# Last layer of a four-layer kernel in another order: blocks of two batches and two shared chunks, second products half a block later, gate steps placed anew

## The chip, the cores and the metric

The kernel is one program on one core of a Trainium2 chip. The metric is the device time of one execution in microseconds (us); lower is better. Three executions of the kernel before took 826.56, 825.09 and 825.10 us, median 825.1 us.

The engines of a core run side by side and meet only at semaphores: TensorE (PE in the profile, its weight loads PEld), VectorE (DVE), ScalarE (ACT), GpSimd (POOL) and SyncE (SP), which issues nearly all DMAs here.

## The reference

Four layers, each added to its input. Activations are 32 batches of 128 rows and 128 features, in float32.

```python
x = x + L0(x, ...)   # 8 experts and one shared network, each silu(x@Wg) * (x@Wu) @ Wd
x = x + L1(x, ...)   # gelu(x@fc1) @ (shared fc2 | an expert of each batch)
x = x + L2(x, ...)   # x @ W[cat of the batch] + b
x = x + L3(x, ...)   # the last layer, below

def _L3_cond_ref(hidden_states, type_label, Wi0, Wi1, Wo, sWi0, sWi1, sWo, g0, g1):
    share_out = gelu(h @ sWi0) * (h @ sWi1) @ sWo          # hidden width 512
    expert_out = gelu(h @ Wi0[label]) * (h @ Wi1[label]) @ Wo[label]   # one of 5 experts for each batch
    gate_in = concat([expert_out[:, 0], share_out[:, 0]])  # row 0 of each batch
    weights = softmax(relu(gate_in @ g0) @ g1)
    return expert_out * w0 + share_out * w1
```

## The kernel before

Everything is kept transposed: a column is a row of the reference, a tile has 128 features on the partitions and 512 columns, which are the four batches of a group. There are 8 groups (g = 0 to 7); two of them make a pair p. Layers 0 to 2 end at about 648 us of the span, layer 3 fills the rest. The change touches layer 3 alone.

Two kinds of matmul do layer 3. The **expert path** works batch by batch in plain float32, because each batch has its own weights: `expert_in(g, j)` makes, for batch j, 4 products of 128x128 into a bank of psG and 4 into a bank of psU, and `expert_down(g, j)` makes 4 products from the hidden tile into psY1. In the profile each of these instructions is two records (x8 for four). The **shared path** works on the whole group, one chunk c of 128 hidden features at a time, with values split into a rounded upper part (hi) and a rest (lo): `shared_in(g, half, c)` makes 3 matmuls of 128x512 into psG and 3 into psU, `shared_down(g, c)` 3 into psY0.

A slot is one group: 8 steps, k = 0 to 7. Before, even steps are batches and even steps always use psG0 and psU0; odd steps are chunks and use psG1 and psU1. TensorE's order in a slot is written out by hand (`l3_slot`, L977): at an even step `expert_in` of batch k/2, then `expert_down` of the batch before it; at an odd step `shared_in` of chunk (k-1)/2, then `shared_down` of the chunk before it. What a step leaves in psG and psU is worked on by the two other engines, each with its own written order over the same k:

- ScalarE: gelu of psG into act (L444). Then, at even steps, the upper part of a shared hidden chunk (`shared_hi`, L423, into xhi). Also the copies of psY1 and psY0 into SBUF (`expert_out` L435, `shared_out` L429), the upper part of the next group's input (L412), and one tanh for the gate (L458).
- VectorE: act times psU into hid (L742, semaphore mul3). Then, at even steps, the rest of a shared hidden chunk (`shared_lo`, recorded at L481, into xlo, semaphore slo). Also the gate's small steps and the mix of the two paths.

`shared_down(g, c)` waits for semaphore slo to reach 4g+c+1, that is for `shared_lo(g, c)`:

```python
pe.wait_ge(slo, 4 * g + (c + 1))
...
mm = three(psY[0][:, :], wset(1, 0, 2, c), wset(1, 1, 2, c), shid(c, 0), shid(c, 1), c == 0, c == FC - 1)
```

The gate of a pair runs while the next pair is computed. `gate_columns` (VectorE, L641 and L643) takes column 0 of each batch from both outputs, `gate_hidden` (TensorE, L955 and L956) multiplies by g0, `gate_relu`, `gate_logits` (TensorE, L962), `gate_max`, the tanh, `gate_weights`, and then `mix_shared` (L687) and `mix_expert` (L698). For each of them a pair (half, k) gives its place: before, `gate_columns` stands on VectorE behind the work of step 6 of the first slot, and `gate_hidden` on TensorE in the same step 6, behind `expert_down` of batch 2.

Slot 0 also holds the rest of layers 1 and 2 (`rest_of_l1`). The weights of a batch (768 KB) go into one of four buffers eb(0) to eb(3); SyncE issues the load of the next group's batch j (`load_expert`, L239) when `expert_down` of this group's batch j is done (e_done), and `expert_in` waits for its landing (eb_in). Slots 2 to 5 are a loop of two rounds, slots 0, 1, 6 and 7 are written out.

Of the kernel before, what the change touches and what calls it, by code (L numbers as in the profile page):

```python
# [51 lines left out]
GATE_STEPS = 12  # L52

# [8 lines left out]
def build_kernel(nc, xt, fside, sgate, idx, wsets, fc1_t, fc1_b, fc2_t, ex_t, tab1, W2, b2,  # L62
                 w3, g0, g1, out):
    with ExitStack() as ctx:
# [254 lines left out]
        def _(sc):  # L319
# [99 lines left out]
            def shared_hi(g, c):  # L419

                sc.wait_ge(mul3, 8 * g + (2 * c + 2))
                reach(sc, d_done, 4 * g + (c - 3 + TL0))
                sc.activation(shid(c, 0), hid[:, (2 * c + 1) % 4, :], ACT.Copy).then_inc(shi, 1)  # L423
# [14 lines left out]
            def l3_slot(g, half, first=False, last=False, mix=None):  # L438

                for k in range(8):  # L440
# [4 lines left out]
                    if k % 2 == 0 and (not first or k >= 2):  # L445
                        shared_hi(*((g, k // 2 - 1) if k else (g - 1, FC - 1)))
                    if k == 1 and not first:
                        expert_out(g - 1)
                    if k == 1 and mix is not None:
                        gate_tanh(mix)  # L450
                    if k == 2 and not first:
                        shared_out(g - 1)
                    if k == 4 and not last:
# [8 lines left out]
            with sc.Fori(1, NPAIR - 1) as p:  # L462
                l3_slot(2 * p, 0)
                l3_slot(2 * p + 1, 1, mix=p - 1)
            l3_slot(NG - 2, 0)
            l3_slot(NG - 1, 1, last=True, mix=NPAIR - 2)
# [12 lines left out]
        def _(ve):  # L479
# [221 lines left out]
            def mix(p, half, k):  # L701
                if (half, k) == (0, 6):
                    gate_columns(p)
                if (half, k) == (0, 7):
                    gate_relu(p)
                if (half, k) == (1, 0):
                    gate_max(p)
                if (half, k) == (1, 2):
                    gate_weights(p)
                    mix_shared(p, 0)  # L710
# [16 lines left out]
            def shared_lo(g, c):  # L727
                ve.wait_ge(shi, 4 * g + (c + 1))
                split_lo(shid(c, 1), hid[:, (2 * c + 1) % 4, :], shid(c, 0), slo)

            def l3_slot(g, half, p=None, first=False):
                for k in range(8):
# [3 lines left out]
                    if k % 2 == 0:  # L736

                        reach(ve, e_done, 4 * g + (k // 2 - 1))
                    else:

                        reach(ve, slo, 4 * g + (k // 2 - 1))
                    ve.tensor_tensor(hid[:, k % 4, :], act[:, k % 2, :], psU[k % 2][:, :], ALU.mult).then_inc(mul3, 1)  # L742
                    if k % 2 == 0 and (not first or k >= 2):
                        shared_lo(*((g, k // 2 - 1) if k else (g - 1, FC - 1)))
# [4 lines left out]
                    if k == 5 and not (isinstance(g, int) and g == NG - 1):  # L749
# [12 lines left out]
            shared_lo(NG - 1, FC - 1)  # L762
# [25 lines left out]
        def _(pe):  # L788
# [287 lines left out]
```

## Time and profile before

| | |
|---|---|
| time, median of 3 | 825.1 us (825.09 to 826.56) |
| the profiled execution | 826.43 us, span 824.6 us |
| PE | 810.2 us busy (98%), 4114 instructions |
| PEld | 689.3 us (84%) |
| DVE | 582.0 us (71%) |
| ACT | 442.0 us (54%) |
| DMA | 41.81 MB, mean 51 GB/s |

Busy time of PE says that a record was open, and the records of matmuls overlap: one of 128x512 lasts 0.39 us while the next starts 0.23 us behind it. So what a stretch of TensorE costs is read from one start to the next, not from the durations. A wait shows as idle time before a record, and because of the same overlap an idle time in the rows is shorter than what was lost.

### The profile page before, as it was taken

What the parts mean: (1) busy time and instruction counts of PE and PEld (TensorE: products, weight loads), DVE (VectorE), ACT (ScalarE), POOL (GpSimd) and SP (SyncE); (2) the same over time, 40 slices, a digit from 0 to 9 for tenths busy, and PEclk for the clock granted to TensorE, in tenths of its full rate; (3) what the DMA queues carried; (4) which work ended last, traced back from release to release, by engine and by line L of the source; (5) the groups of instructions that cost most, each with busy time, mean ns of one, the idle gap of its engine ahead of it and who ended that gap; (6) DMA issues with size and microseconds to landing.
All of it is one profiled execution on the core that took longest, in us unless ns stands there. A gap on an engine that the chain in (4) does not pass through costs nothing. (4 is left out here: it accounts for less than half of the span.)

```text
span 824.6 us, 14028 instructions
## 1 busy us (share of the span) xinstructions
PE 810.2 (98%) x4114; PEld 689.3 (84%) x4114; DVE 582.0 (71%) x1203; ACT 442.0 (54%) x790; POOL 16.8 (2%) x47
## 2 busy tenths in 40 slices
PE   9999999999999999999999999999999999999995
PEld 7888888888888888888888888888899999898984
DVE  6887777777877787778777777787733444465655
ACT  6665555555555555555555555555654334443433
POOL 1200000000000000000000000010011000000000
PEclk9999999999999999999999999999999999999997
DMA  8001001001001001000000200000401145464531
GB/s 306 2 1 39 0 1 40 1 0 41 0 0 38 1 0 39 2 1 27 12 0 1 66 0 0 1 0 0 153 14 35 29 153 174 146 202 155 180 116 51
DMA packets 15472, 41.81 MB, mean 51 GB/s; under 512 B 2658, under 2 KB 7858, under 8 KB 15282
## 3 DMA queue, kind: packets, MB, share of 16 engines
q1 hardware_dynamic: 15266, 40.91, 14.8%
q14 instruction: 47, 0.39, 0.2%
q8 instruction: 15, 0.25, 0.1%
q10 hardware_dynamic: 144, 0.26, 0.1%
HBM read 39.07 MB, written 2.10 MB: 50 GB/s over the span
## 5 line engine op out<-in xcount | busy, mean ns | idle before, releaser
L338 ACT ACTIVATE act<-psG 128x512 f32<-128x512 f32 x288 | 172.3, 598 | 244.5 <-PE psG L793 243.4
L528 DVE TENSOR_TENSOR hid<-act,psU 128x512 f32<-128x512 f32 x288 | 197.8, 687 | 123.4 <-ACT act L338 115.0
L481 DVE TENSOR_TENSOR rbuf<-hid,rbuf 128x512 fp32r<-128x512 f32 x288 | 197.3, 685 | 0.0
L344 ACT ACTIVATE rbuf<-hid 128x512 fp32r<-128x512 f32 x288 | 179.5, 623 | 2.3 <-DVE hid L528 1.8
L791 PE MATMUL psY<-rbuf 128*128 128x512 f32 x288 | 112.0, 389 | 0.0
L792 PE MATMUL psY<-rbuf 128*128 128x512 f32 x288 | 112.0, 389 | 0.0
L793 PE MATMUL psY<-rbuf 128*128 128x512 f32 x288 | 112.0, 389 | 0.0
L791 PE MATMUL psG<-xhi,rbuf 128*128 128x512 f32 x287 | 112.0, 390 | 0.0
L793 PE MATMUL psG<-xlo,rbuf 128*128 128x512 f32 x287 | 111.9, 390 | 0.0
L792 PE MATMUL psG<-xhi,rbuf 128*128 128x512 f32 x287 | 111.9, 390 | 0.0
L791 PE MATMUL psU<-xhi,rbuf 128*128 128x512 f32 x287 | 111.8, 390 | 0.0
L793 PE MATMUL psU<-xlo,rbuf 128*128 128x512 f32 x287 | 111.7, 389 | 0.0
L792 PE MATMUL psU<-xhi,rbuf 128*128 128x512 f32 x287 | 111.7, 389 | 0.0
L509 DVE SCALAR_TENSOR_TENSOR xT<-psY,gates,xT 128x128 f32<-128x128 f32 x288 | 98.9, 345 | 2.3 <-PE psY L793 2.3
L742 DVE TENSOR_TENSOR hid<-act,psU 128x512 f32<-128x512 f32 x64 | 44.0, 688 | 72.7 <-ACT act L444 33.2
L444 ACT ACTIVATE act<-psG 128x512 f32<-128x512 f32 x64 | 38.3, 598 | 98.8 <-PE psG L923 54.6
L791 PEld LDWEIGHTS psY<-rbuf 128*128 128x128 f32 x288 | 54.1, 188 | 11.3 <-issue 0.2
L792 PEld LDWEIGHTS psU<-xhi,rbuf 128*128 128x128 f32 x287 | 54.0, 188 | 11.3
L793 PEld LDWEIGHTS psY<-rbuf 128*128 128x128 f32 x288 | 54.1, 188 | 11.2
L792 PEld LDWEIGHTS psY<-rbuf 128*128 128x128 f32 x288 | 54.1, 188 | 11.2
L793 PEld LDWEIGHTS psG<-xlo,rbuf 128*128 128x128 f32 x287 | 54.0, 188 | 11.3
L792 PEld LDWEIGHTS psG<-xhi,rbuf 128*128 128x128 f32 x287 | 54.0, 188 | 11.2
(133 smaller groups left out, 901.6 us busy)
## 6 DMA issues: line engine op xcount, KB each, us to landing
raw<-in_w SPq DMA_DIRECT2D x16, 768.0 KB, 4.4
ebuf<-in_w SPq DMA_DIRECT2D x16, 768.0 KB, 4.5
raw<-in_wsets SPq DMA_DIRECT2D x9, 768.0 KB, 4.4
wcat<-in_W SPq DMA_DIRECT2D x32, 64.0 KB, 1.8
xT<-in_xt SPq DMA_DIRECT2D x7, 256.0 KB, 5.2
out_x<-h SPq DMA_DIRECT2D x6, 256.0 KB, 5.4
exT<-in_ex_t SPq DMA_DIRECT2D x1, 1024.0 KB, 9.5
raw<-in_wsets SPq DMA_DIRECT2D x2, 256.0 KB, 4.0
```

What stands on the lines that cost most here:

```text
L338: sc.activation(act[:, c % 2, :], psG[c % 2][:, :], ACT.Silu).then_inc(silu_done, 1)
L344: sc.activation(ring((s - 1) // FC % 2, k, 0), hid[:, k, :], ACT.Copy).then_inc(hi_done, 1)
L444: sc.activation(act[:, k % 2, :], psG[k % 2][:, :], ACT.Gelu_apprx_tanh).then_inc(gelu3, 1)
L481: ve.tensor_tensor(dst, value, hi.bitcast(F32), ALU.subtract).then_inc(done, 1)
L509: ve.scalar_tensor_tensor(out=xb, in0=psY[s // FC % 2][:, c * P:(c + 1) * P], scalar=gates[:, bass.ds(T - 8, 1)], in1=xb, op0=ALU.mult, op ...
L528: ve.tensor_tensor(hid[:, c, :], act[:, c % 2, :], psU[c % 2][:, :], ALU.mult).then_inc(mul_done, 1)
L742: ve.tensor_tensor(hid[:, k % 4, :], act[:, k % 2, :], psU[k % 2][:, :], ALU.mult).then_inc(mul3, 1)
L791: pe.matmul(bank_, whi, mhi, start=start, stop=False)
L792: pe.matmul(bank_, wlo, mhi, start=False, stop=False)
L793: return pe.matmul(bank_, whi, mlo, start=False, stop=stop)
```

## The change

The steps of a slot get another order. Steps 0, 1, 4 and 5 are now the four batches (`E_AT`), steps 2, 3, 6 and 7 the four chunks (`S_AT`). The banks go by the step's parity, so each path uses psG0/psU0 and psG1/psU1 in turn, and hid's four tiles are used as 0 and 1 by batches, 2 and 3 by chunks. The second products come in twos, half a block later: at step 0 `expert_down` of batches 2 and 3 of the group before, at step 2 `shared_down` of its chunks 2 and 3, at step 4 `expert_down` of batches 0 and 1, at step 6 `shared_down` of chunks 0 and 1, each time ahead of the step's own products. The number of matmuls, activations and vector operations stays what it was.

On ScalarE `shared_hi` moves to steps 3, 4, 7 and 0, on VectorE `shared_lo` to steps 4, 5, 0 and 1. The gate: `gate_columns` at step 4, `gate_relu` at 5, `gate_max` at 6, `gate_weights` at 7 of the first slot, `mix_shared(p, 0)` at step 1 of the second; `gate_hidden` at step 5 and `gate_logits` at step 6 on TensorE. The wait for the input's lower part (xslo) moves from step 0 to step 2.

```diff
+E_AT = (0, 1, 4, 5)
+S_AT = (2, 3, 6, 7)
...
@@ -442,15 +444,17 @@
                     sc.wait_ge(g3, K + 1)
                     reach(sc, mul3, K - 1)
                     sc.activation(act[:, k % 2, :], psG[k % 2][:, :], ACT.Gelu_apprx_tanh).then_inc(gelu3, 1)
-                    if k % 2 == 0 and (not first or k >= 2):
-                        shared_hi(*((g, k // 2 - 1) if k else (g - 1, FC - 1)))
+                    if k == 0 and not first:
+                        shared_hi(g - 1, FC - 1)
+                    if k in (3, 4, 7):
+                        shared_hi(g, (3, 4, 7).index(k))
                     if k == 1 and not first:
                         expert_out(g - 1)
-                    if k == 1 and mix is not None:
+                    if k == 7 and mix is not None:
                         gate_tanh(mix)
-                    if k == 2 and not first:
+                    if k == 3 and not first:
                         shared_out(g - 1)
-                    if k == 4 and not last:
+                    if k == 5 and not last:
                         split_x3(g + 1, 1 - half)
...
             def mix(p, half, k):
+                if (half, k) == (0, 4):
+                    gate_columns(p)
+                if (half, k) == (0, 5):
+                    gate_relu(p)
                 if (half, k) == (0, 6):
-                    gate_columns(p)
+                    gate_max(p)
                 if (half, k) == (0, 7):
-                    gate_relu(p)
-                if (half, k) == (1, 0):
-                    gate_max(p)
-                if (half, k) == (1, 2):
                     gate_weights(p)
+                if (half, k) == (1, 1):
                     mix_shared(p, 0)
                 if (half, k) == (1, 3):
                     mix_shared(p, 1)
...
-                        reach(ve, e_done, 4 * g + (k // 2 - 1))
+                    if k in E_AT:
+                        reach(ve, e_done, 4 * g + (E_AT.index(k) - 1))
                     else:
-
-                        reach(ve, slo, 4 * g + (k // 2 - 1))
+                        reach(ve, slo, 4 * g + (S_AT.index(k) - 1))
                     ve.tensor_tensor(hid[:, k % 4, :], act[:, k % 2, :], psU[k % 2][:, :], ALU.mult).then_inc(mul3, 1)
-                    if k % 2 == 0 and (not first or k >= 2):
-                        shared_lo(*((g, k // 2 - 1) if k else (g - 1, FC - 1)))
+                    if k < 2 and not first:
+                        shared_lo(g - 1, k + 2)
+                    if k in (4, 5):
+                        shared_lo(g, k - 4)
                     if first:
                         rest_of_l1(k)
                     if p is not None:
                         mix(p, half, k)
-                    if k == 5 and not (isinstance(g, int) and g == NG - 1):
+                    if k == 6 and not (isinstance(g, int) and g == NG - 1):
                         x3_lo(g + 1, 1 - half)
...
 
                 pe.wait_ge(eb_in[j], 16 * g + 16)
                 xb = xT[:, bass.ds(g * GT + j * P, P)]
+                k = E_AT[j]
                 for bank_, w, free, done in ((psG, 0, gelu3, g3), (psU, 1, mul3, u3)):
-                    reach(pe, free, 8 * g + (2 * j - 1))
+                    reach(pe, free, 8 * g + (k - 1))
                     for c in range(FC):
                         at = w * F + c * P
-                        mm = pe.matmul(bank_[0][:, c * P:(c + 1) * P], eb(j)[:, at:at + P], xb, start=True, stop=True)
+                        mm = pe.matmul(bank_[k % 2][:, c * P:(c + 1) * P], eb(j)[:, at:at + P], xb, start=True, stop=True)
                     mm.then_inc(done, 1)
 
             def shared_in(g, half, c):
                 for bank_, q, free, done in ((psG, 0, gelu3, g3), (psU, 1, mul3, u3)):
-                    reach(pe, free, 8 * g + 2 * c)
-                    three(bank_[1][:, :], wset(1, 0, q, c), wset(1, 1, q, c), xs_hi[:, half, :], xs_lo[:, half, :],
+                    reach(pe, free, 8 * g + (S_AT[c] - 1))
+                    three(bank_[c % 2][:, :], wset(1, 0, q, c), wset(1, 1, q, c), xs_hi[:, half, :], xs_lo[:, half, :],
                           True, True).then_inc(done, 1)
...
             def gate_hidden(p):
@@ -964,26 +971,34 @@
                 mm.then_inc(gate_pe, 1)
 
             def mix(p, half, k):
+                if (half, k) == (0, 5):
+                    gate_hidden(p)
                 if (half, k) == (0, 6):
-                    gate_hidden(p)
-                if (half, k) == (1, 0):
...
             def l3_slot(g, half, p=None, first=False):
 
                 for k in range(8):
-                    if k == 0:
+                    if k == 0 and not first:
+                        expert_down(g - 1, 2)
+                        expert_down(g - 1, 3)
+                    if k == 4 and not first:
+                        expert_down(g, 0)
+                        expert_down(g, 1)
+                    if k == 2:
                         pe.wait_ge(xslo, g + 1)
-                    if k % 2 == 0:
-                        expert_in(g, k // 2)
                         if not first:
-                            expert_down(*((g, k // 2 - 1) if k else (g - 1, GB - 1)))
+                            shared_down(g - 1, 2)
+                            shared_down(g - 1, 3)
+                    if k == 6:
+                        shared_down(g, 0)
+                        shared_down(g, 1)
+                    if k in E_AT:
+                        expert_in(g, E_AT.index(k))
                     else:
-                        shared_in(g, half, k // 2)
+                        shared_in(g, half, S_AT.index(k))
                     if first:
                         rest_of_l1(k)
-                    if k % 2 == 1 and (not first or k >= 3):
-                        shared_down(*((g, k // 2 - 1) if k >= 3 else (g - 1, FC - 1)))
                     if p is not None:
                         mix(p, half, k)
...
 
                     l2(NG - 1, 1, NPAIR)
                     expert_down(0, 0)
-                if k == 6:
+                if k == 5:
                     expert_down(0, 1)
-                    expert_down(0, 2)
...
             p = NPAIR - 1
-            expert_down(NG - 1, GB - 1)
-            shared_down(NG - 1, FC - 1)
+            expert_down(NG - 1, 2)
+            expert_down(NG - 1, 3)
+            shared_down(NG - 1, 2)
+            shared_down(NG - 1, 3)
             gate_hidden(p)
             gate_logits(p)
```

TensorE in the second half of slot 6, where a gate is worked on. Names: hid is the expert path's hidden tile, xhi and xlo are the shared path's hidden parts, xs_hi and xs_lo its input. Before, from the last matmul of `shared_down` in step 5 to `shared_in` of step 7:

```order
L793 MATMUL psY0<-xlo,rbuf 128x512
L923 MATMUL psG0<-xT,ebuf 128x128 [waits gelu3,eb_in3]
L923 MATMUL psG0<-xT,ebuf 128x128 x3
L923 MATMUL psU0<-xT,ebuf 128x128 [waits mul3]
L923 MATMUL psU0<-xT,ebuf 128x128 x3
L948 MATMUL psY1<-hid,ebuf 128x128 [waits mul3]
L948 MATMUL psY1<-hid,ebuf 128x128 x3
L955 MATMUL psX1<-gS,g0s 128x8 [waits gate_dve]
L956 MATMUL psX1<-gE,g0s 128x8
L791 MATMUL psG1<-xs_hi,rbuf 128x512 [waits gelu3]
L792 MATMUL psG1<-xs_hi,rbuf 128x512
L793 MATMUL psG1<-xs_lo,rbuf 128x512
```

Now, from `expert_in` of batch 3 (step 5) to `shared_in` of step 6:

```order
L930 MATMUL psG1<-xT,ebuf 128x128 [waits gelu3,eb_in3]
L930 MATMUL psG1<-xT,ebuf 128x128 x3
L930 MATMUL psU1<-xT,ebuf 128x128 [waits mul3]
L930 MATMUL psU1<-xT,ebuf 128x128 x3
L962 MATMUL psX1<-gS,g0s 128x8 [waits gate_dve]
L963 MATMUL psX1<-gE,g0s 128x8
L797 MATMUL psY0<-xhi,rbuf 128x512 [waits s_out,slo]
L798 MATMUL psY0<-xhi,rbuf 128x512
L799 MATMUL psY0<-xlo,rbuf 128x512
L797 MATMUL psY0<-xhi,rbuf 128x512 [waits slo]
L798 MATMUL psY0<-xhi,rbuf 128x512
L799 MATMUL psY0<-xlo,rbuf 128x512
```

The gate's product stood between `expert_down` and `shared_in`; it now stands directly behind `expert_in`. Behind it come two `shared_down` in a row, each with its own wait for slo, where there was one in each step.

VectorE in the same slot, steps 4 to 6. Before:

```order
L742 TENSOR_TENSOR hid<-act,psU 128x512 [waits e_done,u3,gelu3]
L481 TENSOR_TENSOR xlo<-hid,xhi 128x512 [waits shi]
L742 TENSOR_TENSOR hid<-act,psU 128x512 [waits slo,u3,gelu3]
L481 TENSOR_TENSOR xs_lo<-xT,xs_hi 128x512 [waits xshi]
L742 TENSOR_TENSOR hid<-act,psU 128x512 [waits e_done,u3,gelu3]
L481 TENSOR_TENSOR xlo<-hid,xhi 128x512 [waits shi]
L641 COPY gS<-w 128x8 [waits s_out]
L643 COPY gE<-h 128x8 [waits e_out]
```

Now, the same steps:

```order
L745 TENSOR_TENSOR hid<-act,psU 128x512 [waits e_done,u3,gelu3]
L485 TENSOR_TENSOR xlo<-hid,xhi 128x512 [waits shi]
L645 COPY gS<-w 128x8 [waits s_out]
L647 COPY gE<-h 128x8 [waits e_out]
L745 TENSOR_TENSOR hid<-act,psU 128x512 [waits e_done,u3,gelu3]
L485 TENSOR_TENSOR xlo<-hid,xhi 128x512 [waits shi]
L651 TENSOR_SCALAR ghid<-psX 128x8 [waits gate_pe]
L745 TENSOR_TENSOR hid<-act,psU 128x512 [waits slo,u3,gelu3]
L655 COPY glog<-psX 128x16 [waits gate_pe]
L658 TENSOR_TENSOR gmax<-glog 128x8 [waits gate_dve]
L660 TENSOR_TENSOR gdiff<-glog,gmax 128x16 [waits gate_dve]
L485 TENSOR_TENSOR xs_lo<-xT,xs_hi 128x512 [waits xshi]
```

Each product into hid (L742 before, L745 now) of a batch step is now followed by a `shared_lo` (xlo); steps 2, 3, 6 and 7 have none. The second `shared_lo` of a half stands behind the product of step 5, which waits for psU of step 5 (u3).

VectorE in slot 7, its steps 0 to 2, where the same holds for chunks 2 and 3 of group 6. Before:

```order
L742 TENSOR_TENSOR hid<-act,psU 128x512 [waits e_done,u3,gelu3]
L481 TENSOR_TENSOR xlo<-hid,xhi 128x512 [waits shi]
L651 COPY glog<-psX 128x16 [waits gate_pe]
L654 TENSOR_TENSOR gmax<-glog 128x8 [waits gate_dve]
L656 TENSOR_TENSOR gdiff<-glog,gmax 128x16 [waits gate_dve]
L742 TENSOR_TENSOR hid<-act,psU 128x512 [waits slo,u3,gelu3]
L742 TENSOR_TENSOR hid<-act,psU 128x512 [waits e_done,u3,gelu3]
L481 TENSOR_TENSOR xlo<-hid,xhi 128x512 [waits shi]
```

Now:

```order
L745 TENSOR_TENSOR hid<-act,psU 128x512 [waits u3,e_done,gelu3,gate_dve]
L485 TENSOR_TENSOR xlo<-hid,xhi 128x512 [waits shi]
L745 TENSOR_TENSOR hid<-act,psU 128x512 [waits e_done,u3,gelu3]
L485 TENSOR_TENSOR xlo<-hid,xhi 128x512 [waits shi]
L691 SCALAR_TENSOR_TENSOR w<-w,gw,xT 128x128 x4
L745 TENSOR_TENSOR hid<-act,psU 128x512 [waits slo,u3,gelu3] x2
```

There was one `shared_lo` (of chunk 3) at step 0; there are now two, and the second, that of chunk 3, stands behind the product of step 1.

## Rows read from the trace of the kernel before

**Rows 1.** The page: busy us of each engine (share) and instructions.

```profile
PE 810.2 (98%) x4114; PEld 689.3 (84%) x4114; DVE 582.0 (71%) x1203; ACT 442.0 (54%) x790; POOL 16.8 (2%) x47
```

**Rows 2.** Busy time by stretch: us, engines, granted clock, DMA share, GB/s.

```profile
740.00:760.00 20.00, 19.30 (x138) 17.68 (x137) 9.19 (x23) 7.90 (x16) 0.00 (x0) 1.00 0.43 153
...
800.00:824.00 24.00, 14.39 (x91) 12.47 (x89) 15.60 (x54) 8.51 (x19) 0.00 (x0) 0.82 0.12 44
```

**Rows 3.** Waits from 620 to 824: us in total, times, longest.

```profile
PE psX L955 <- DVE gE L643: 3.1, 4, 1.0
...
PE psY L791 <- DVE xlo L481: 0.9, 1, 0.9
```

**Rows 4.** TensorE in order, slot 1: start, us, line, operation, count, idle before.

```profile
670.83 0.40 PE L791 MATMUL psY<-xhi,rbuf 128*128 128x512 f32 x1
...
671.53 1.05 PE L923 MATMUL psG<-xT,raw 128*128 128x128 f32 x8
672.42 1.06 PE L923 MATMUL psU<-xT,raw 128*128 128x128 f32 x8
673.31 1.06 PE L948 MATMUL psY<-hid,ebuf 128*128 128x128 f32 x8
...
674.44 0.39 PE L792 MATMUL psG<-xs_hi,rbuf 128*128 128x512 f32 x1
```

**Rows 5.** VectorE in the same stretch.

```profile
673.57 0.69 DVE L742 TENSOR_TENSOR hid<-act,psU 128x512 f32<-128x512 f32 x1 [1.80 <-PE psU L923]
674.17 0.69 DVE L481 TENSOR_TENSOR xlo<-hid,xhi 128x512 fp32r<-128x512 f32 x1
```

**Rows 6.** All engines at the end of slot 7.

```profile
810.05 0.39 PE L791 MATMUL psY<-xhi,rbuf 128*128 128x512 f32 x1
...
811.96 0.69 DVE L481 TENSOR_TENSOR xlo<-hid,xhi 128x512 fp32r<-128x512 f32 x1
812.70 0.19 PEld L791 LDWEIGHTS psY<-xhi,rbuf 128*128 128x128 f32 x1 [1.09 <-DVE xlo L481]
812.70 0.50 PE L791 MATMUL psY<-xhi,rbuf 128*128 128x512 f32 x1 [0.90 <-DVE xlo L481]
...
813.03 0.39 PE L792 MATMUL psY<-xhi,rbuf 128*128 128x512 f32 x1
```

**Rows 7.** TensorE around the two gate products, slots 6 and 7.

```profile
786.80 1.06 PE L948 MATMUL psY<-hid,ebuf 128*128 128x128 f32 x8
788.56 0.39 PE L955 MATMUL psX<-gS,g0s 128*128 128x8 f32 x2 [0.70 <-DVE gE L643]
...
789.34 0.40 PE L792 MATMUL psG<-xs_hi,rbuf 128*128 128x512 f32 x1
...
792.99 1.06 PE L948 MATMUL psY<-hid,ebuf 128*128 128x128 f32 x8
...
794.57 0.39 PE L792 MATMUL psG<-xs_hi,rbuf 128*128 128x512 f32 x1
```

**Rows 8.** TensorE in slot 0, steps 4 and 5.

```profile
662.51 1.06 PE L948 MATMUL psY<-hid,raw 128*128 128x128 f32 x8
...
664.57 0.40 PE L793 MATMUL psU<-xs_lo,rbuf 128*128 128x512 f32 x1
...
665.39 0.40 PE L792 MATMUL psY<-xhi,rbuf 128*128 128x512 f32 x1
```

**Rows 9.** VectorE in the same steps.

```profile
663.70 0.69 DVE L742 TENSOR_TENSOR hid<-act,psU 128x512 f32<-128x512 f32 x1 [3.24 <-PE psY L948]
```

**Rows 10.** SyncE in order, a pair apart.

```profile
738.43 5.13 SPq L239 DMA_DIRECT2D raw<-in_w  x2
...
778.47 5.13 SPq L239 DMA_DIRECT2D raw<-in_w  x2
```

**Rows 11.** DMA issues of layer 3: size, median us to landing.

```profile
ebuf<-in_w SPq DMA_DIRECT2D x14, 768.0 KB, 4.5
```

**Rows 12.** DMA issues from 0 to 20 us, all queues loaded.

```profile
raw<-in_wsets SPq DMA_DIRECT2D x2, 768.0 KB, 7.2
```

More of the change, by code:

```diff
@@ L419, in shared_hi @@
             def shared_hi(g, c):
-                sc.wait_ge(mul3, 8 * g + (2 * c + 2))
+                sc.wait_ge(mul3, 8 * g + (S_AT[c] + 1))
                 reach(sc, d_done, 4 * g + (c - 3 + TL0))
-                sc.activation(shid(c, 0), hid[:, (2 * c + 1) % 4, :], ACT.Copy).then_inc(shi, 1)
+                sc.activation(shid(c, 0), hid[:, 2 + c % 2, :], ACT.Copy).then_inc(shi, 1)
             def shared_out(g):
@@ L462, in _ @@
             with sc.Fori(1, NPAIR - 1) as p:
[L463 to L466, printed above, removed]
+                l3_slot(2 * p, 0, mix=p - 1)
+                l3_slot(2 * p + 1, 1)
+            l3_slot(NG - 2, 0, mix=NPAIR - 2)
+            l3_slot(NG - 1, 1, last=True)
             shared_hi(NG - 1, FC - 1)
@@ L728, in shared_lo @@
                 ve.wait_ge(shi, 4 * g + (c + 1))
-                split_lo(shid(c, 1), hid[:, (2 * c + 1) % 4, :], shid(c, 0), slo)
+                split_lo(shid(c, 1), hid[:, 2 + c % 2, :], shid(c, 0), slo)
             def l3_slot(g, half, p=None, first=False):
@@ L761, in _ @@
             p = NPAIR - 1
-            shared_lo(NG - 1, FC - 1)
+            shared_lo(NG - 1, 2)
+            shared_lo(NG - 1, 3)
             gate_columns(p)
@@ L941, in expert_down @@
             def expert_down(g, j):
-                pe.wait_ge(mul3, 8 * g + (2 * j + 1))
+                pe.wait_ge(mul3, 8 * g + (E_AT[j] + 1))
                 if j == 0:
@@ L948, in expert_down @@
                     mm = pe.matmul(psY[1][:, j * P:(j + 1) * P], eb(j)[:, at:at + P],
-                                   hid[:, 2 * j % 4, c * P:(c + 1) * P], start=c == 0, stop=c == FC - 1)
+                                   hid[:, j % 2, c * P:(c + 1) * P], start=c == 0, stop=c == FC - 1)
                 mm.then_inc(e_done, 1)
@@ L974, in l3_slot @@
                 for k in range(8):
-                    if k == 0:
+                    if k == 0 and not first:
[5 more added lines that the diff above has]
+                    if k == 2:
                         pe.wait_ge(xslo, g + 1)
-                    if k % 2 == 0:
-                        expert_in(g, k // 2)
                         if not first:
-                            expert_down(*((g, k // 2 - 1) if k else (g - 1, GB - 1)))
+                            shared_down(g - 1, 2)
[5 more added lines that the diff above has]
+                        expert_in(g, E_AT.index(k))
                     else:
-                        shared_in(g, half, k // 2)
+                        shared_in(g, half, S_AT.index(k))
                     if first:
                         rest_of_l1(k)
-                    if k % 2 == 1 and (not first or k >= 3):
-                        shared_down(*((g, k // 2 - 1) if k >= 3 else (g - 1, FC - 1)))
                     if p is not None:
```

## The prediction

> **What bounds the kernel now.** I read four views in this order.
>
> First the page: TensorE is busy 98% of the span [rows 1]. The busy times by stretch say where it is not: a stretch of 20 us in layer 3 has 19.30 us of PE at a granted clock of 1.00, only the last one falls to 0.82, behind the matmuls [rows 2]. VectorE has 9.19 and ScalarE 7.90 of those 20 us, so neither can be the bound by its amount of work; they matter only by when they deliver.
>
> Then the waits. From 620 us on TensorE waits for somebody in two rows: four times for the gate's columns, 3.1 us together, and once for the rest of a shared hidden chunk, 0.9 us [rows 3]. All else that it does is back to back.
>
> Then its records in order, to see what one thing costs from start to start. Four expert products (x8) take 0.89 us (671.53 to 672.42 to 673.31). A shared_down is 0.70 us (670.83 to 671.53), so a shared_in, twice as many matmuls, is 1.40 us. From expert_down's start to the second matmul of the shared_in behind it are 1.13 us, which is 0.89 + 0.23 with 0.01 over [rows 4]. So going from one path to the other costs nothing today, and a step pair is 3 x 0.89 + 9 x 0.233 = 4.77 us, a slot 19.07 us. Control: SyncE's loads stand 40.04 us apart from pair to pair [rows 10], two slots are 38.15, and the remaining 1.9 us are what one gate adds to TensorE (below).
>
> Last, how fast a product gets back to TensorE. I call T the moment at which TensorE is through with the psU products of a batch and would start the next thing; here T = 673.31. VectorE starts the product into hid at 673.57, T + 0.26, and the next vector operation at 674.17, 0.60 later [rows 5]. From the start of a rest (L481) to the shared_down that waits for it are 0.74 us, 811.96 to 812.70 [rows 6]. So a shared_down whose rest stands on VectorE behind the product of that same batch can start at T + 0.26 + 0.60 + 0.74 = T + 1.60 at the earliest.
>
> **What the change does, part by part.** The instructions are the same in number and kind, so the sum is one of waits: those that go, those that come.
>
> *Fewer changes of path.* 8 in a slot become 4. By the row above one costs 0.01 us at most; 32 fewer are 0 to 0.3 us. I take 0.
>
> *The new waits.* At step 6 TensorE goes from expert_in of batch 3 (end T) into shared_down of chunk 0, then of chunk 1. Chunk 0's rest stands behind the product of step 4, which is one expert_in (1.78 us) earlier: ready at T - 1.78 + 1.60 = T - 0.18, in time, with a narrow margin. Chunk 1's rest stands on VectorE behind the product of step 5, and that product waits for the very psU that ends at T: ready at T + 1.60. TensorE is there at T + 0.70. It stands still for 0.90 us, and the first matmul after a wait takes 0.33 us to the next (812.70 to 813.03 [rows 6]) where 0.23 is usual: 1.00 us lost. Queued behind the waiting matmul is all the rest of the slot, and no engine can catch that up, because TensorE is the bound. At step 2 it is the same once more: chunk 3's rest stands behind the product of step 1, and two shared_down stand directly behind expert_in of step 1. Before, each shared_down had an expert_in, an expert_down and a shared_in between the product and itself, some 4 us, which is why the rows of the waits show just one such wait.
>
> How many: step 2 in slots 1 to 7 is 7. Step 6 in slots 1 to 7 is 7 more, of which the first slots of three pairs (2, 4 and 6) have gate_hidden between expert_in and the first shared_down. In slot 0 it is another way to the same: expert_down of batch 1 stands between expert_in of batch 3 and the shared_down, and the product of step 5 must wait for it, since it overwrites the tile of hid that this expert_down reads. Such a product starts 0.30 us behind the expert_down it waits for (662.51 + 0.89 = 663.40 [rows 8], 663.70 [rows 9]). So the product starts at T + 0.89 + 0.30, its rest is ready at T + 1.19 + 1.34 = T + 2.53, and TensorE is there at T + 0.89 + 0.70 = T + 1.59: 0.94 idle, again about 1.0 lost. With that one, 15 waits: 12 uncovered, 3 covered.
>
> Price of gate_hidden: gate_logits, which waits for nothing, makes the way from expert_down's start to the second shared_in matmul 1.58 us (792.99 to 794.57) instead of 1.13, so four such records cost 0.45 us [rows 7]. With 0.45 us ahead of the shared_down the wait is 0.45 us and the loss 0.55.
>
> Sum of what comes: 12 x 1.00 + 3 x 0.55 = 13.65 us. Bounds of one loss: 0.90 if the slow first matmul doesn't come, 1.17 by the nearest row that shows a whole one, the wait at the end of slot 7: from 810.05, behind 0.70 + 0.89 us of work, TensorE should go on at 811.64, goes on at 812.70, and loses 0.10 more [rows 6]. That one has another cause (a mix ahead of the rest), so I stay with 1.00, to which the steps of its own add up. For the 15 losses the ends are 12 x 0.90 + 3 x 0.45 = 12.2 and 12 x 1.17 + 3 x 0.72 = 16.2.
>
> One rule of the Trainium skill bears on the price. "TensorE: Matmul & The Clock Gate", in the section on the array's architecture (engine queue depths), says that TensorE's queue can take a weight load ahead of matmuls that are still under way, while matmuls keep their order. If the weights of the waiting product were loaded during the wait, the 0.10 us of its slow first matmul would be saved, and the sum of what comes would be 12.15 us. The row speaks against it: the weight load of the waiting product starts at 812.70, at the same time as its matmul, after 1.09 us idle [rows 6], so the wait holds the load as well.
>
> *The gate.* Before, gate_hidden waits for columns that VectorE takes at the end of the same step: 786.80 to 789.34 is 2.54 us, 1.13 without a gate, 0.45 for the work, so 0.96 us are lost [rows 7], three times (the fourth wait of the row is behind the last slot and stays): 2.9 us go. Now the columns are taken at step 4 and gate_hidden comes one expert_in later. What it might still wait (a tenth of a us) is covered by the wait of chunk 1 behind it. gate_relu, gate_max, the tanh, gate_weights and the mixes stand on VectorE and ScalarE behind the piece that TensorE waits for, not ahead of it, in every step that counts; VectorE's half-empty slots hold them. If one came ahead it would cost its length, 0.17 to 1.1 us, three times.
>
> *Slot 0.* One shared_down waits there today: 664.57 to 665.39 is 0.82 where 0.46 is usual, 0.36 us [rows 8], because its rest stands behind the product at 663.70 that waited for expert_down [rows 9]. This wait goes, and the one counted above for slot 0 takes its place: 0.36 us less here.
>
> *The end.* Slot 7 ends with shared_in; call its end T too (before, 810.05). VectorE does the product, a mix, then the rests: the first starts at T + 1.91 as before (811.96), the second 0.60 later. Before, shared_down, expert_down, wait to T + 2.65, shared_down: 1.16 us lost. Now two expert_down (1.78), wait to T + 2.65, two shared_down, whose second finds its rest ready: 0.87 + 0.10 = 0.97 us lost. A gain of 0.19.
>
> *Loads of the weights.* SyncE now gets its releases in twos. From expert_down of batches 0 and 1 to expert_in of the next group are two expert_in, two shared_down, two shared_in and two expert_down, 3.56 + 1.40 + 2.80 + 1.78 = 9.5 us, plus a wait of about 1. One load takes 4.5 us [rows 11]. Two at once were never seen in layer 3; 7.2 us with every queue loaded is the dearest row [rows 12]. Both fit, so I take 0.
>
> **The sum.** 13.65 - 2.88 - 0.36 - 0.19 = +10.2 us. The profiled execution took 826.4 us, its span 824.6; a profile of the changed kernel should take 836.6 with a span of 834.8. The median of the runs stands 1.3 us under the profiled one, so I predict 825.1 + 10.2 = 835.3 us. By the bounds of the loss (12.2 to 16.2), and a few tenths for the rest, 833.5 to 838.
>
> **The rivals.**
>
> *The waits don't come or are far shorter* (5%). Then only the gains count: 825.1 - 3.4 = 821.7, faster. The mechanism would be that VectorE gets the second rest done before TensorE has finished the first shared_down, within 0.70 us of T. For it: TensorE shows almost no wait for a rest now, and VectorE has over half its time free. Against it: the rest stands behind a product that can't start before T, and the three durations of its way are measured. It decides below 0.29 us for one loss (3.4 us of gains over 12 waits, the three covered ones gone); half of my price would give 827.8, still slower. To losses of just about that size I give 2%, a result within 0.2%, 823.4 to 826.8, which is about what a measurement of this kernel can tell from no change.
>
> *The pair of loads comes too late* (3%). If the two shared one load's rate and each ran as slowly as the dearest row [rows 12], the second would land at 14.4 us and not at about 11, some 3 us late, in 13 half slots: +40, 874 us. For it: twice the demand at once. Against it: DMA engines are busy 0.43 of the time in such a stretch, at 153 GB/s [rows 2].
>
> *The clock falls in the pauses* (3%). Two pauses of 0.9 us in every slot might bring the granted clock from 2.4 to 1.2 GHz for a part of it. If a tenth of layer 3's 8 x 19.07 = 153 us ran at half rate, +15: 850 us. Against it: pauses of that length at the gate leave 1.00 [rows 2], and behind the 1.06 us pause at 811.64 the matmuls come at full rate again. Only the long end of the kernel shows 0.82.
>
> **How the numbers follow.** The forecast has 87%: 835.3, range 833.5 to 838. The rivals above it hold 6%, those below 7%. My range goes a little further, to 831.5 for waits shorter than my chain and to 839 for longer ones. Faster 5%, the same 2%, slower 93%.
>
> **What would show it.** In the profile after: a row of PE psY waiting for DVE xlo, 16 times with the one at the end, most with 0.73 us idle (0.90 less the overlap of the records, 0.40 - 0.23), three with about 0.3, some 10 us in all; that row wrong in number means my reading of the order is wrong, wrong in length the chain of 1.60. The wait for gE only once, behind the last slot, about 1 us. Loads 42.6 us apart from pair to pair (38.15 + 0.90 for the gate's work + 3.55). The clock at 1.00 up to 800 us. DVE and ACT busy as before. If expert_in waits for eb_in, the second rival is right; if no shared_down waits, the first.

## The result, and the profile after

The changed kernel takes 837.13 us (median of 4 runs, 836.89 to 837.54), the kernel before 825.69 (4 runs, 825.09 to 826.56). The ratio is 1.014, with a 95% interval of 1.0128 to 1.0153: slower by 11.4 us, where +10.2 (835.3) was forecast. The profiled executions took 826.43 and 837.05 us, their spans 824.6 and 835.2.

The first part of the page of the changed kernel:

```profile
PE 813.6 (97%) x4114; PEld 688.2 (82%) x4114; DVE 582.0 (70%) x1203; ACT 441.7 (53%) x790; POOL 16.8 (2%) x47
```

TensorE's share fell from 98% to 97% while its instructions stayed 4114 [rows 1]; DVE and ACT have the same busy time. The work is the same, and the waits are not. TensorE's waits from 620 us on (total us, times, longest), which answer to [rows 3]:

```profile
PE psY L797 <- DVE xlo L485: 10.6, 16, 1.0
...
PE psX L962 <- DVE gE L647: 1.0, 1, 1.0
```

The wait for the gate's columns is left once, behind the last slot. The wait for a rest of the shared path (DVE xlo), once before, now comes 16 times: twelve times with 0.70 to 0.82 us idle, once with 1.01, and three times with 0.21 or 0.22, where the forecast had about 0.3. One of them in slot 1, from TensorE's records in order; this answers to [rows 4]:

```profile
674.90 1.06 PE L930 MATMUL psU<-xT,raw 128*128 128x128 f32 x8
675.72 0.47 PE L797 MATMUL psY<-xhi,rbuf 128*128 128x512 f32 x1
676.03 0.39 PE L798 MATMUL psY<-xhi,rbuf 128*128 128x512 f32 x1
...
677.40 0.50 PE L797 MATMUL psY<-xhi,rbuf 128*128 128x512 f32 x1 [0.75 <-DVE xlo L485]
677.74 0.39 PE L798 MATMUL psY<-xhi,rbuf 128*128 128x512 f32 x1
```

and VectorE's two records beside it, as in [rows 5], with ScalarE's record of the upper part that this rest needs (673.81 us):

```profile
673.81 0.62 ACT L425 ACTIVATE xhi<-hid 128x512 fp32r<-128x512 f32 x1
...
676.05 0.69 DVE L745 TENSOR_TENSOR hid<-act,psU 128x512 f32<-128x512 f32 x1 [0.50 <-ACT act L446]
676.66 0.68 DVE L485 TENSOR_TENSOR xlo<-hid,xhi 128x512 fp32r<-128x512 f32 x1
```

TensorE is through with psU at T = 674.90 + 0.89 = 675.79. VectorE starts the product at T + 0.26 and the rest 0.61 later; the upper part was ready at 674.43, long before. TensorE goes on with the second shared_down at 677.40, T + 1.61. Its second matmul stands at 677.74 where without a wait it would be at 676.72, so 1.02 us are lost, although the row's idle time says 0.75.

A half slot is four steps, 0 to 3 or 4 to 7. Its length can be read off the starts of the two expert_down (x16) at the head of each:

```profile
670.44 1.95 PE L955 MATMUL psY<-hid,ebuf 128*128 128x128 f32 x16
...
681.00 1.95 PE L955 MATMUL psY<-hid,raw 128*128 128x128 f32 x16
```

10.56 us. The same steps without a wait are 9.54 us (half of the 19.07 that follow from [rows 4]). And the second half of slot 2, which holds a gate's products, with both halves of slot 3:

```profile
702.12 1.95 PE L955 MATMUL psY<-hid,raw 128*128 128x128 f32 x16
...
713.22 1.95 PE L955 MATMUL psY<-hid,ebuf 128*128 128x128 f32 x16
...
723.78 1.95 PE L955 MATMUL psY<-hid,raw 128*128 128x128 f32 x16
...
734.45 0.72 PE L955 MATMUL psY<-hid,ebuf 128*128 128x128 f32 x5
```

11.10, 10.56 and 10.67 us. Loads (SyncE's issues, [rows 10]) are 42.88 us apart from pair to pair, where 42.6 was forecast and 40.04 stood before:

```profile
725.01 1.57 SPq L241 DMA_DIRECT2D raw<-in_w  x2
...
767.89 1.57 SPq L241 DMA_DIRECT2D raw<-in_w  x2
```

Where the time went is told best by the stretch from the first matmul of layer 3 to the gate's first copy behind the last slot (gS). I use it below for all kernels, since it leaves out the start of the kernel, which varies by itself (last section): 648.31 to 814.33 before, 166.02 us; 648.12 to 825.35 after, 177.23 us; +11.21.

### The profile page after: what moved, and what is told of

Its sections match the earlier page's. It is cut to its first block and busy times, and to the rows that moved or that the text cites. A ratio compares the mean times of both kernels' runs of the same rounds, so it can differ in the third digit from the quotient of the medians.

```text
span 835.2 us, 14035 instructions
## 1 busy us (share of the span) xinstructions
PE 813.6 (97%) x4114; PEld 688.2 (82%) x4114; DVE 582.0 (70%) x1203; ACT 441.7 (53%) x790; POOL 16.8 (2%) x47
## 5 line engine op out<-in xcount | busy, mean ns | idle before, releaser
L745 DVE TENSOR_TENSOR hid<-act,psU 128x512 f32<-128x512 f32 x64 | 44.0, 688 | 83.8 <-ACT act L446 38.4
L797 PEld LDWEIGHTS psY<-rbuf 128*128 128x128 f32 x288 | 54.1, 188 | 11.3 <-issue 0.2
L799 PEld LDWEIGHTS psY<-rbuf 128*128 128x128 f32 x288 | 54.1, 188 | 11.3
L799 PEld LDWEIGHTS psG<-xlo,rbuf 128*128 128x128 f32 x287 | 54.0, 188 | 11.3
L799 PEld LDWEIGHTS psU<-xlo,rbuf 128*128 128x128 f32 x287 | 54.0, 188 | 11.3
L797 PEld LDWEIGHTS psU<-xhi,rbuf 128*128 128x128 f32 x287 | 54.0, 188 | 11.2
L797 PEld LDWEIGHTS psG<-xhi,rbuf 128*128 128x128 f32 x287 | 54.0, 188 | 11.2
```

The source lines that it names most:

```text
L797: pe.matmul(bank_, whi, mhi, start=start, stop=False)
L799: return pe.matmul(bank_, whi, mlo, start=False, stop=stop)
```

## The experiments

Seven of them change the order of a few instructions of layer 3, one does one instruction twice. Each is built on the changed kernel, except for the gate alone and the gate alone with the end, which are built on the kernel before. "Stretch" is the one just defined, from one profiled execution each.

| kernel | median us | before, same chip | stretch us |
|---|---|---|---|
| before | 825.69 | | 166.02 |
| changed | 837.13 | 825.69 | 177.23 |
| second shared_down later | 822.39 | 825.99 | 163.24 |
| gate alone | 821.70 | 825.99 | 163.14 |
| later at step 2 only | 828.95 | 825.99 | 170.04 |
| rest twice | 847.58 | 825.99 | 188.37 |
| later, and the end | 822.06 | 826.25 | 162.29 |
| gate alone, and the end | 823.06 | 826.25 | 162.85 |
| gate product later | 821.92 | 826.25 | 161.86 |
| cover away | 837.86 | 826.25 | 178.56 |

### The second shared_down later

```diff
                         if not first:
                             shared_down(g - 1, 2)
-                            shared_down(g - 1, 3)
+                    if k == 3 and not first:
+                        shared_down(g - 1, 3)
                     if k == 6:
                         shared_down(g, 0)
+                    if k == 7:
                         shared_down(g, 1)
```

> The changed kernel, but the second shared_down of each two stands one shared_in later on TensorE (step 2: chunk 2, step 3: chunk 3 of the group before; step 6: chunk 0, step 7: chunk 1). Everything else, the blocks of two, the banks, the gate, is kept. My theory (each second shared_down waits for a rest that can be ready 1.60 us after the end of expert_in at the earliest): TensorE now comes at 2.10 us, so all 15 waits go, 12 x 1.00 + 3 x 0.55 = 13.65 us and the few tenths by which they were longer; 837.1 - 14.2 = about 823, some 3 us below the kernel before. Rival A (the blocks themselves cost, by their paired weight loads or by a bank used twice in a row for one path): the waits go but the time stays above 826. Rival B (TensorE's waits only mirror another engine that is late by then): the waits reappear before the next instruction and the time stays at about 837.

Measured: 822.39 us (821.72 to 823.88), ratio to before 0.996 (0.9946 to 0.9973). The stretch is 13.99 us shorter than the changed kernel's, 14.2 were expected. TensorE's waits:

```profile
PE psX L962 <- DVE gE L647: 1.0, 1, 1.0
...
PE psY L797 <- DVE xlo L485: 0.7, 1, 0.7
```

The 15 waits are gone, the two that are left stand at the end of the last slot and behind it. The blocks, the banks and the paired loads are all still there, and the stretch is 2.78 us shorter than before the change. So they are not the reason for the 11 us; what is left for them is at most the 0.65 us worked out below. TensorE's half slots (starts of the two expert_down):

```profile
677.56 1.95 PE L955 MATMUL psY<-hid,raw 128*128 128x128 f32 x16
...
687.10 1.95 PE L955 MATMUL psY<-hid,ebuf 128*128 128x128 f32 x16
...
696.68 1.95 PE L955 MATMUL psY<-hid,raw 128*128 128x128 f32 x16
...
707.30 0.94 PE L955 MATMUL psY<-hid,ebuf 128*128 128x128 f32 x7
```

9.54, 9.58, and 10.62 with a gate. The gate alone (next run) has twice as many changes between the paths, and besides the waits of slot 0 and of the end that cost it 0.36 + 0.19 us more by the forecast. Yet its stretch is 0.10 us shorter. So halving the path changes gains nothing that can be seen, as the rows of before said, and some 0.65 us were given back. A later run (the gate product later) finds 0.43 of them; where the other 0.2 us are was not tried.

### The gate alone

```diff
-                if (half, k) == (0, 6):
+                if (half, k) == (0, 4):
                     gate_columns(p)
```

in VectorE's order of the kernel before.

> The kernel before with one line changed: VectorE takes the gate's columns at step 4 of the first slot and not at step 6. TensorE's gate_hidden stays at step 6. My theory: the wait for them (0.96 us lost, three times) goes, and nothing else changes: 2.9 us less than before, 822.8 beside 825.7. Rival (the wait is short because VectorE's steps 4 to 6 are then late, or something else holds TensorE there): less than 1 us.

Measured: 821.70 us (821.60 to 822.52), ratio 0.9946 (0.9933 to 0.996); the stretch 163.14 us, 2.88 less than before. TensorE around gate_hidden, to be held against [rows 7]:

```profile
705.21 1.06 PE L948 MATMUL psY<-hid,ebuf 128*128 128x128 f32 x8
706.10 0.29 PE L955 MATMUL psX<-gS,g0s 128*128 128x8 f32 x2
...
706.78 0.40 PE L792 MATMUL psG<-xs_hi,rbuf 128*128 128x512 f32 x1
```

From expert_down's start to the second matmul of shared_in are 1.57 us, where 2.54 stood. The one line is worth its 0.96 us three times. The median fell by 4.3 us, more than the stretch. In the profiled executions layer 3 begins 1.52 us sooner (646.79 us of the span, 648.31 before), ahead of all that was edited; the last section has more on it. That this start makes up the rest of the median's fall is not shown, since only one execution of each kernel has a trace.

### Later at step 2 only

```diff
                         if not first:
                             shared_down(g - 1, 2)
-                            shared_down(g - 1, 3)
+                    if k == 3 and not first:
+                        shared_down(g - 1, 3)
```

> As the run with every second shared_down later, but only at steps 2 and 3; at step 6 the two stand together as in the changed kernel. Theory: 7 waits of 1.00 (to 1.05) us go, 8 stay: 837.1 - 7.2 = 829.9. Rival (the two waits of a slot are one delay that moves: without the first, the second grows): much less than 7 us.

Measured: 828.95 us (828.31 to 829.98); the stretch is 7.19 us shorter than the changed kernel's. The wait row:

```profile
PE psY L797 <- DVE xlo L485: 5.3, 9, 0.8
```

9 waits for 16. The longest that is left is 0.8 us, so they did not grow. The waits of step 2 and of step 6 are independent of each other, and the seven that went are worth 1.03 us each on average.

### The rest twice

```diff
             def shared_lo(g, c):
                 ve.wait_ge(shi, 4 * g + (c + 1))
+                if c % 2:
+                    split_lo(shid(c, 1), hid[:, 2 + c % 2, :], shid(c, 0), twice)
+                    ve.wait_ge(twice, 2 * g + (c // 2 + 1))
                 split_lo(shid(c, 1), hid[:, 2 + c % 2, :], shid(c, 0), slo)
```

> The changed kernel with one instruction more on VectorE ahead of each rest that TensorE waits for: the rest of chunks 1 and 3 is worked out twice, the second behind the end of the first. Theory (the way product, rest, shared_down is what TensorE waits for, link by link): each of the 15 waits grows by about 0.72 us (0.69 and a few hundredths), also the three covered ones, and the one at the end by 0.5: 837.1 + 11.3 = 848.4. Rival (the wait is for something else, a weight load or ScalarE's upper part, that ends near that time): less than half of that.

Measured: 847.58 us (847.03 to 847.92); the stretch is 11.14 us longer than the changed kernel's, 11.3 were expected. From TensorE's records in order, the wait in slot 1:

```profile
677.24 0.50 PE L801 MATMUL psY<-xhi,rbuf 128*128 128x512 f32 x1 [1.47 <-DVE xlo L486]
```

and the row of the waits:

```profile
PE psY L801 <- DVE xlo L486: 21.5, 17, 1.5
```

In all there are 17 waits and 21.5 us, as at the end a second shared_down waits too. In slot 1, 1.47 us idle where 0.75 stood: VectorE's 0.72 us come through whole. So what TensorE waits for is VectorE's way from the product to the rest, and not a weight load that ends near that time. The edit stands behind the wait for ScalarE's upper part and can't rule that out by itself; the records of the changed kernel do, in which this part ends at 674.43 and the rest starts at 676.66 us.

### The two at the end, and the gate product

Three more edits try what is left. First, on top of "second shared_down later" and of "gate alone", VectorE works out the last rests of slot 7 ahead of the last mix of the pair before:

```diff
-                if (half, k) == (1, 7):
+                if (half, k) == (1, 7) and not isinstance(p, int):
                     mix_expert(p, 1)
...
             shared_lo(NG - 1, 3)
+            mix_expert(p - 1, 1)
```

> The run with every second shared_down later (822.4), and besides VectorE works out the last two rests of slot 7 ahead of the last mix_expert of the pair before. Theory of the end (two rests stand behind a mix of 1.13 us, so that TensorE waits 0.97 us for the first of them): the second rest is ready 2.4 us behind the end of shared_in, when TensorE comes to it, and the wait goes: 1.0 us less, about 821.4, with no wait for xlo left in the profile. Rival (the mix then stands in the way of the gate's last steps, which are the end of the kernel): 0 or more.

> The kernel before with the gate's columns at step 4 (821.7), and the same at the end: the last rest ahead of the last mix_expert. Here the rest must wait for its upper part on ScalarE, which ends 1.60 us behind the end of shared_in, while it starts at 1.91 today: 0.3 us less, about 821.4. Rival (all of the mix's 1.13 us comes back, as it should if only VectorE's order counted): 1.0 us less or more.

Measured in the stretch: 0.95 us less on the first, 0.29 less on the second; 1.0 and 0.3 were expected. In the first no matmul waits for xlo any more, and only a weight load shows 0.2 us:

```profile
PEld psY L798 <- DVE xlo L485: 0.2, 1, 0.2
```

and VectorE's records in order show both rests (x2) done before the mix:

```profile
806.56 0.69 DVE L745 TENSOR_TENSOR hid<-act,psU 128x512 f32<-128x512 f32 x1 [1.25 <-ACT act L446]
807.17 1.47 DVE L485 TENSOR_TENSOR xlo<-hid,xhi 128x512 fp32r<-128x512 f32 x2
...
808.56 1.13 DVE L702 SCALAR_TENSOR_TENSOR h<-h,gw,w 128x128 f32<-128x128 f32 x4
```

In the second, by the records of the three engines in order, the rest follows ScalarE's upper part, which ends at 807.99 + 0.63 = 808.62, and TensorE follows the rest:

```profile
807.99 0.63 ACT L423 ACTIVATE xhi<-hid 128x512 fp32r<-128x512 f32 x1 [0.88 <-DVE hid L742]
808.65 0.69 DVE L481 TENSOR_TENSOR xlo<-hid,xhi 128x512 fp32r<-128x512 f32 x1 [0.69 <-ACT xhi L423]
...
809.40 0.50 PE L792 MATMUL psY<-xhi,rbuf 128*128 128x512 f32 x1 [0.64 <-DVE xlo L481]
```

So the same move is worth three times as much in the new order as in the old one. What TensorE waits for there is the rest of chunk 2, whose upper part ScalarE has ready at 806.92 us, before VectorE is through with the last product. In the old order it is the rest of chunk 3, of that last product itself, and it soon meets ScalarE. The medians don't show this: 822.06 against 822.39, and 823.06 against 821.70, the second the wrong way. Its layer 3 began at 648.19 us of the span, that of the gate alone at 646.79, again ahead of all that was edited.

Then gate_hidden one shared_down later, on top of the first:

```diff
-                if (half, k) == (0, 5):
-                    gate_hidden(p)
...
                     if k == 6:
                         shared_down(g, 0)
+                        if half == 0 and p is not None:
+                            gate_hidden(p)
```

> As the run with the second shared_down and the end changed, and TensorE's gate_hidden one shared_down later, at step 6 between shared_down of chunk 0 and shared_in. Theory (a gate product directly behind expert_in waits 0.08 us for its columns and makes a half slot 0.16 us longer than where it stands behind expert_down in the old order): 0.3 to 0.5 us less over three pairs. Rival (what is lost at the gate is the change between small and large matmuls, wherever it stands): 0.

Measured: 821.92 us (820.74 to 822.22), the stretch 0.43 us less than without. The half slot with the gate:

```profile
697.78 1.95 PE L956 MATMUL psY<-hid,raw 128*128 128x128 f32 x16
...
708.24 0.94 PE L956 MATMUL psY<-hid,ebuf 128*128 128x128 f32 x7
```

10.46 us where it was 10.62, and 10.46 is 9.54 and two gate products of 0.46. Directly behind expert_in the gate product does not quite find its columns ready.

### The cover away

The changed kernel with gate_hidden behind both shared_down of step 6:

```diff
-                if (half, k) == (0, 5):
-                    gate_hidden(p)
...
                         shared_down(g, 1)
+                        if half == 0 and p is not None:
+                            gate_hidden(p)
```

> The changed kernel (837.1) with one step moved: TensorE's gate_hidden stands behind the two shared_down of step 6 and no longer ahead of them. Theory (three of the 15 waits are covered by the 0.46 us of gate_hidden): these three now cost 1.02 to 1.13 and the product its 0.46 us besides, against 0.66 and 0.45 measured for the covered ones: 1.1 to 1.4 us more, 838.4. Rival (the wait's length is given by VectorE alone, whatever TensorE does meanwhile, or gate_hidden is late and lengthens it): 0, or a gain.

Measured: 837.86 us (837.20 to 838.58) beside 837.13, not resolved by the medians; the stretch is 1.33 us longer, inside the expected 1.1 to 1.4. The half slot with the gate:

```profile
702.31 1.95 PE L955 MATMUL psY<-hid,raw 128*128 128x128 f32 x16
...
709.37 0.50 PE L797 MATMUL psY<-xhi,rbuf 128*128 128x512 f32 x1 [0.82 <-DVE xlo L485]
...
713.86 0.83 PE L955 MATMUL psY<-hid,ebuf 128*128 128x128 f32 x6
```

11.55 us for 11.10, and the wait is 0.82 us idle again, where 0.21 stood. gate_hidden did fill a part of three waits, 0.45 us of each.

## Why the prediction was right, step by step

Its sum against what the rows show, with 9.54 us for a half slot that waits for nothing:

| term | forecast us | measured us |
|---|---|---|
| 12 uncovered waits | 12.00 | 8 x 1.02 + 2 x 1.13 + 1.37 + 1.05 (slot 0) = 12.84 |
| 3 covered waits | 1.65 | 0.66 + 0.67 + 0.56 = 1.89 |
| gate | -2.88 | -2.88 |
| slot 0, old wait | -0.36 | gone, -0.36 |
| end | -0.19 | -0.19 |
| sum | +10.2 | +11.3 (stretch: +11.21) |

*The new waits* were right in place, number and cause: 15 and the one at the end. The run with the second shared_down later took the 15 away, the one at step 2 only took seven of them, and the one with the rest twice made them longer by what it put between product and rest. In sum they came to 1.1 us more than forecast. Three pieces of this follow; the remaining 0.2 us are the eight plain waits, 1.02 us each where 1.00 was put, and slot 0's 1.05.

First, the chain of 1.60 us was read in slot 1, which is written out. In slot 3, inside the loop, the first product of the half starts 0.35 us behind the end of psU and not 0.26, and so does the one of step 5 (727.36 + 0.35, and 729.14 + 0.36, T being 0.89 behind the start of psU):

```profile
727.71 0.69 DVE L745 TENSOR_TENSOR hid<-act,psU 128x512 f32<-128x512 f32 x1 [1.93 <-PE psU L930]
...
729.50 0.69 DVE L745 TENSOR_TENSOR hid<-act,psU 128x512 f32<-128x512 f32 x1 [0.50 <-PE psU L930]
```

The rest and the wait move with it, to 0.82 us idle. That touched two uncovered waits and, with the same 0.1 us (in slot 2 the product starts at T + 0.36), two covered ones. It is not the loop as such: the first halves of slots 3 and 4 take 10.56 and 10.55 us, and in slot 4 the product starts at T + 0.26 again. The prediction had no row of a loop slot for the chain. The trace of before has one, in the loop: a product at 732.82 us behind a psU that ends at 732.44, 0.38 us. The 0.1 us is the term that it lacked. What makes it so was not tried.

Second, the covered wait, start by start:

```profile
706.58 1.06 PE L930 MATMUL psU<-xT,ebuf 128*128 x8
707.55 0.39 PE L962 MATMUL psX<-gS,g0s 128*128 128x8 f32 x2
...
709.18 0.50 PE L797 MATMUL psY<-xhi,rbuf 128*128 128x512 f32 x1 [0.21 <-DVE xlo L485]
709.51 0.40 PE L798 MATMUL psY<-xhi,rbuf 128*128 128x512 f32 x1
```

T is 707.47. gate_hidden starts 0.08 us late, the second shared_down at T + 1.71, and its second matmul at 709.51, which is 1.11 us behind where T + 0.70 + 0.23 would have it; of these 0.45 are gate_hidden's. The forecast said that it might wait a tenth and that the wait behind it would cover that. It does; the excess is the 0.1 us above, and the third covered wait, in slot 6 behind the loop, cost 0.56 as forecast.

Third, one wait of slot 7 was 1.01 us idle and cost 1.37, for VectorE started the product of step 1 at 0.61 us behind T. The cover-away run has it too (1.02). With the rest twice that wait is no longer than its neighbours (1.37 idle, 1.46 and 1.47 around it). What holds VectorE there stays open.

*The gate*: exact, by the run that did it alone. *The loads in twos*: those of batches 2 and 3 land in 5.0 us (median) where 4.5 stood [rows 11], those of batches 0 and 1 in 4.5 where 4.4 stood, and no wait for them is in the waits.

*The clock* stayed at 1.00 with two pauses of 0.9 us in every slot, as in [rows 2]:

```profile
740.00:760.00 20.00, 19.07 (x127) 16.66 (x127) 8.84 (x24) 7.38 (x15) 0.00 (x0) 1.00 0.48 167
```

so the rival of the falling clock is out. The run with pauses of 1.6 us shows no sudden loss either: its granted clock is 1.00 from 740 to 760 and from 780 to 820 us.

*The slow first matmul* was paid: from 677.40 to 677.74 in the wait shown above, 0.34 us where 0.23 is usual. The weight loads that wait for xlo are 16 as well, 17.3 us together. The rule of the Trainium skill on the queue ("TensorE: Matmul & The Clock Gate", engine queue depths in the section on the architecture) speaks of a weight load taken ahead of matmuls that are under way. Had it held for the load of a matmul that waits for a semaphore, the 0.10 us would have been spared. In this trace it doesn't: all 16 waiting loads start within 0.01 us of their matmuls.

*The first rival*, no waits and 821.7 us, is near what the kernel takes with the second shared_down later, 822.4, so its sum of the gains was about right; the order that was forecast does not reach it.

*The profiled sum and the median.* The stretch gives +11.2, the span +10.6, since the steps behind the last slot took 0.42 us less (next section) and layer 3 began 0.19 us earlier. The medians give +11.4; the four runs before lie at 825.1 (two) and at 826.3 and 826.6, and the profiled one, 826.4, is like the longer two. The time of 837.13 is 1.8 us above the 835.3 that were forecast: 0.6 of this is the median before, 825.1 from three runs and 825.69 from four, and 1.2 the change itself.

The best of all is 4.3 us below the kernel before (821.92 beside 826.25, ratio 0.9948, 0.9935 to 0.9962). Most of it is one line, the gate's columns at step 4 (821.70 beside 825.99). In the stretch the new order adds 1.0 us to that, when its waits are gone, its gate product is later and both ends are mended (161.86 beside 162.85).

## What to carry to other kernels

Where one engine is back to back, putting two consumers in a row in place of one gained nothing here by the changes that it saves, and cost 11 us by the distance that it takes away. So measure, from one row each, the time from a product's last input to the consumer that may start (here 1.60 us), and keep that much of other work between them. Moving every second shared_down by one step (from 0.70 to 2.10 us behind T) turned +11.4 us into -3.6, the gate's gain included. Before a block order is rewritten, look for the waits that the bound engine has today: here the one that counted most, for the gate's columns, was cured by one line.

## What the runs showed of the hardware

The start. TensorE's first matmuls on 512 columns stand 0.42 us apart before, where 0.23 is usual, although the granted clock of 4 to 7 us is given as 1.00. From its records in order, of before:

```profile
5.96 0.63 PE L818 MATMUL psG<-xhi,rbuf 128*128 128x512 f32 x1
6.38 0.63 PE L820 MATMUL psG<-xlo,rbuf 128*128 128x512 f32 x1
...
9.77 0.40 PE L792 MATMUL psU<-xhi,rbuf 128*128 128x512 f32 x1
```

and of the gate alone, with the same instructions there:

```profile
6.26 0.40 PE L816 MATMUL psU<-xhi,rbuf 128*128 128x512 f32 x1
6.49 0.39 PE L818 MATMUL psU<-xhi,rbuf 128*128 128x512 f32 x1
...
8.25 0.39 PE L792 MATMUL psU<-xhi,rbuf 128*128 128x512 f32 x1
```

The last row of each is the eleventh such matmul: 9.77 us and 8.25, 1.52 apart, which is just what layer 3 begins later (648.31 and 646.79). In all ten profiled executions layer 3 begins 638.5 to 638.7 us behind that eleventh matmul, which stands at 7.9 to 8.3 us three times and at 9.3 to 9.8 seven times. So the variation of 1.5 us is made in the first 10 us, by matmuls at about half their rate, and none of the edits is in it. What decides how many of them are slow was not tried. The spans of 21 runs of the kernel before reach from 822.6 to 824.8. Differences under 1.5 us were therefore read in the stretch alone.

The clock at the end. Behind the last slot TensorE has next to nothing to do. Before, the granted clock fell to 0.82 and then to 0.50, the lower of the two levels (1.2 GHz), and the four records of gate_logits took 1.02 us (from 815.50). The busy times by stretch, as in [rows 2]:

```profile
814.00:816.00 2.00, 1.11 (x7) 1.02 (x7) 0.41 (x3) 0.29 (x1) 0.00 (x0) 0.82 0.00 0
816.00:818.00 2.00, 0.52 (x3) 0.43 (x2) 1.01 (x7) 0.21 (x1) 0.00 (x0) 0.50 0.00 0
```

After, 11 us later, it was still 1.00 and 0.98, and the four records took 0.61 us (from 826.52):

```profile
825.00:827.00 2.00, 1.09 (x8) 1.00 (x8) 0.41 (x3) 0.32 (x1) 0.00 (x0) 1.00 0.00 0
827.00:829.00 2.00, 0.13 (x2) 0.04 (x1) 1.31 (x9) 0.21 (x1) 0.00 (x0) 0.98 0.03 8
```

These are 0.41 us that the prediction did not have. Of the ten kernels, the six with the blocks of two and the rest once show 0.61; before, the two with the gate alone, and the rest twice show 1.02.
